# Cross-attention with two heads in 64-row halves of the array, and the value products of two key blocks issued together

### What is the reference?

```python
q = (query @ Wq.T).reshape(B, Sq, H, dk).transpose(0, 2, 1, 3)
k = (key @ Wk.T).reshape(B, Sk, H, dk).transpose(0, 2, 1, 3)
v = (value @ Wv.T).reshape(B, Sk, H, dk).transpose(0, 2, 1, 3)
scores = jnp.einsum('bhqd,bhkd->bhqk', q, k) / jnp.sqrt(jnp.float32(dk))
scores = jnp.where(causal[None, None], scores, jnp.float32(-1000000000.0))
p = jax.nn.softmax(scores, axis=-1)
x = jnp.einsum('bhqk,bhkd->bhqd', p, v)
```

### What was edited?

Two heads lie side by side, one in rows 0 to 63 of the array and one in rows 64 to 127. The six products of parts become a lead stack of three (48 rows, and the two rows of the maxima) and a fine stack of three (48 rows); the scores of a head are two accumulated products. Units take the lead stack only, for two heads at once, into two banks; one reduce covers both. PSUM is dealt out anew: three single banks for scores instead of two pairs, two pairs of banks for units instead of three single ones. The exponential goes head by head, and the value products of two steps are issued one after the other. The stacks are loaded by twice as many transfers. Not shown: the rows of ones come from DRAM, and GpSimd builds a second triangle and a turned identity, each used in its halves, for the mask of the units.

```diff
-Q_PARTS = (0, 0, 0, 1, 1, 2)
-K_PARTS = (0, 1, 2, 0, 1, 0)
-STACK = len(Q_PARTS) * DK
+LEAD_TERMS = ((0, 0), (1, 0), (0, 1))
+FINE_TERMS = ((0, 2), (1, 1), (2, 0))
+STACK = len(LEAD_TERMS) * DK
+PAIRS2 = GH // 2
+ROWS2 = 64
...
-UNITS = [[(i, h, k, min(CH, min(P * (i + 1), S_CTX) - k)) for i in range(TPC * c, TPC * (c + 1)) for h in range(GH)
+UNITS = [[(i, h, k, min(CH, min(P * (i + 1), S_CTX) - k)) for i in range(TPC * c, TPC * (c + 1)) for h in range(PAIRS2)
...
-        return UNITS[CHUNKS[x[1]][1]][x[2]][3] + 64 if x[0] == "unit" else 600
+        return 2 * UNITS[CHUNKS[x[1]][1]][x[2]][3] + 96 if x[0] == "unit" else 600
...
 def key_stack(sp, m, g):
-    for r, part in enumerate(K_PARTS):
-        sp.dma_start(m.ks[r * DK:(r + 1) * DK, g % 2, :].rearrange("k (h t) -> k h t", h=GH),
-                     m.k2_parts[part, g * GH:(g + 1) * GH, :, 0:KT].rearrange("h k t -> k h t")
-                     ).then_inc(m.s_stack[g % 2], 16)
+    for terms, stack in ((LEAD_TERMS, m.ks), (FINE_TERMS, m.kf)):
+        for r, (_, part) in enumerate(terms):
+            heads = m.k2_parts[part, g * GH:(g + 1) * GH, :, 0:KT].rearrange("(m e) k t -> e k m t", e=2)
+            for e in range(2):
+                sp.dma_start(stack[e * ROWS2 + r * DK:e * ROWS2 + (r + 1) * DK, g % 2, :]
+                             .rearrange("k (m t) -> k m t", m=PAIRS2), heads[e]).then_inc(m.s_stack[g % 2], 16)
 def query_stack(sp, m, g, first, end, sem):
-    for r, part in enumerate(Q_PARTS):
-        sp.dma_start(m.qs[r * DK:(r + 1) * DK, g % 2, :].rearrange("k (h t) -> k h t", h=GH)[:, :, first:end],
-                     m.q2_parts[part, g * GH:(g + 1) * GH, :, first:end].rearrange("h k t -> k h t")
-                     ).then_inc(sem, 16)
+    for terms, stack in ((LEAD_TERMS, m.qs), (FINE_TERMS, m.qf)):
+        for r, (part, _) in enumerate(terms):
+            heads = m.q2_parts[part, g * GH:(g + 1) * GH, :, first:end].rearrange("(m e) k t -> e k m t", e=2)
+            for e in range(2):
+                sp.dma_start(stack[e * ROWS2 + r * DK:e * ROWS2 + (r + 1) * DK, g % 2, :]
+                             .rearrange("k (m t) -> k m t", m=PAIRS2)[:, :, first:end], heads[e]).then_inc(sem, 16)
+
+
+TAIL_DMAS = 2 * (len(LEAD_TERMS) + len(FINE_TERMS))
+STACK_DMAS = 2 * TAIL_DMAS
...
-    PRING, RING = 4, 3
+    PRING, RING, SRING = 4, 2, 3
...
-        p_st = m.pb("p_st", [P, 2, 2, CH], F32, st)
-        p_ring = m.pb("p_ring", [P, RING, CH], F32, st)
+        p_st = m.pb("p_st", [P, SRING, CH], F32, st)
+        p_ring = m.pb("p_ring", [P, RING, 2, CH], F32, st)
...
                 def transposed_scores(n, pair):
                     _, rho, g, c, j, off = steps[n]
+                    if pair == 0 and n == 0:
+                        pe.wait_ge(m.s_ones, 16 * 4)
                     if pair == 0 and n in FIRST_OF:
-                        pe.wait_ge(s_rows[rho % 2], 16 * (rho // 2 + 1))
-                    if n >= 1:
-                        pe.wait_ge(s_exp, 2 * n + pair - 1)
-                    for h in (0, 1):
-                        hh = 2 * pair + h
-                        last = pe.matmul(p_st[0:keys[j], pair, h, off:CH],
-                                         ks[:, g % 2, hh * KT + j * P:hh * KT + j * P + keys[j]],
-                                         qs[:, g % 2, hh * T + c * CH + off:hh * T + (c + 1) * CH],
-                                         start=True, stop=True)
-                    last.then_inc(s_st, 1)
+                        pe.wait_ge(s_rows[rho % 2], 32 * (rho // 2 + 1))
+                    for e in range(2):
+                        x = GH * n + 2 * pair + e
+                        if x >= SRING:
+                            pe.wait_ge(s_exp, x - SRING + 1)
+                    kcols = slice(pair * KT + j * P, pair * KT + j * P + keys[j])
+                    qcols = slice(pair * T + c * CH + off, pair * T + (c + 1) * CH)
+                    for e in range(2):
+                        x = GH * n + 2 * pair + e
+                        pe.matmul(p_st[0:keys[j], x % SRING, off:CH],
+                                  ks[e * ROWS2:e * ROWS2 + STACK + 2, g % 2, kcols],
+                                  qs[e * ROWS2:e * ROWS2 + STACK + 2, g % 2, qcols], start=True, stop=False)
+                    for e in range(2):
+                        x = GH * n + 2 * pair + e
+                        pe.matmul(p_st[0:keys[j], x % SRING, off:CH],
+                                  kf[e * ROWS2:e * ROWS2 + STACK, g % 2, kcols],
+                                  qf[e * ROWS2:e * ROWS2 + STACK, g % 2, qcols],
+                                  start=False, stop=True).then_inc(s_st, 1)
                 def values(n):
                     _, rho, g, c, j, off = steps[n]
@@ -767,35 +796,41 @@
                     if n in diagonal:
                         pe.wait_ge(s_mask, diagonal.index(n) + 1)
                     else:
-                        pe.wait_ge(s_exp, 2 * n + 2)
+                        pe.wait_ge(s_exp, GH * (n + 1))
                     for hh in range(GH):
                         last = pe.matmul(p_acc[32 * hh:32 * hh + 32, off:CH], vg[0:keys[j], g % 2, j, hh, :],
                                          pw[0:keys[j], n % PRING, hh, off:CH], start=(j == 0), stop=(n in LAST_OF))
                     last.then_inc(s_pv, 1)
-                def unit(bank, rho, u):
+                def unit(banks, rho, u):
                     g, c = CHUNKS[rho]
-                    i, h, k0, w = UNITS[c][u]
+                    i, pair, k0, w = UNITS[c][u]
                     if u == 0:
-                        pe.wait_ge(m.s_stack[g % 2], 16 * 2 * len(Q_PARTS) * (g // 2 + 1))
+                        pe.wait_ge(m.s_stack[g % 2], 16 * STACK_DMAS * (g // 2 + 1))
                         if g == 0 and c == NC // 2:
-                            pe.wait_ge(m.s_tail, 16 * len(Q_PARTS))
+                            pe.wait_ge(m.s_tail, 16 * TAIL_DMAS)
                     diag = k0 <= i * P < k0 + w
-                    last = pe.matmul(bank[:, 0:w], qs[0:STACK, g % 2, h * T + i * P:h * T + (i + 1) * P],
-                                     ks[0:STACK, g % 2, h * KT + k0:h * KT + k0 + w], start=True, stop=not diag)
+                    for e in range(2):
+                        last = pe.matmul(banks[:, e, 0:w],
+                                         qs[e * ROWS2:e * ROWS2 + STACK, g % 2, pair * T + i * P:pair * T + (i + 1) * P],
+                                         ks[e * ROWS2:e * ROWS2 + STACK, g % 2, pair * KT + k0:pair * KT + k0 + w],
+                                         start=True, stop=not diag)
                     if diag:
-                        last = pe.matmul(bank[:, i * P - k0:w], m.identb[:], m.mask[:, 0:w - (i * P - k0)],
-                                         start=False, stop=True)
+                        for part, (eye, tri) in enumerate(((m.identb, m.mask), (m.eye_turned, m.mask_turned))):
+                            for e in range(2):
+                                rows = slice(e * ROWS2, (e + 1) * ROWS2)
+                                last = pe.matmul(banks[:, e, i * P - k0:w], eye[rows, :],
+                                                 tri[rows, 0:w - (i * P - k0)], start=False, stop=(part == 1))
                     return last
...
-                        bank = p_ring[:, e % RING, :]
+                        bank = p_ring[:, e % RING, 0, :]
                         if e >= RING:
                             pe.wait_ge(s_taken, e - RING + 1)
                         if kind == "unit":
-                            last = unit(bank, *what)
+                            last = unit(p_ring[:, e % RING], *what)
...
+                held = []
                 for place in range(3):
                     ring(-1, place)
                 for n in range(NSTEP + 2):
@@ -813,7 +849,11 @@
                             transposed_scores(n, pair)
                         ring(n, pair)
                     if 1 <= n <= NSTEP:
-                        values(n - 1)
+                        held.append(n - 1)
+                        if len(held) == 2 or n - 1 in LAST_OF:
+                            for step in held:
+                                values(step)
+                            held.clear()
...
-                        a.wait_ge(s_st, 2 * n + pair + 1)
-                        a.activation(pw[0:keys[j], n % PRING, 2 * pair:2 * pair + 2, off:CH],
-                                     p_st[0:keys[j], pair, :, off:CH], ACT.Exp, scale=1.0 / 4.0).then_inc(s_exp, 1)
+                    for h in range(GH):
+                        x = GH * n + h
+                        a.wait_ge(s_st, x + 1)
+                        a.activation(pw[0:keys[j], n % PRING, h, off:CH], p_st[0:keys[j], x % SRING, off:CH],
+                                     ACT.Exp, scale=1.0 / 4.0).then_inc(s_exp, 1)
...
+                mx_pairs = mx_part[:].rearrange("p (m e a) n -> p m e a n", e=2, a=TPC)
...
```

(92 more changed lines are left out.)

### What does the profiler show before the change?

The page is one execution under the profiler, slowest core; times in us unless marked ns, Lnnn a source line. Parts: engine busy times, 40 slices in busy tenths (PEclk is TensorE's granted clock), DMA queues, the critical chain, the costliest instruction groups (busy, mean ns, idle before and its releaser), DMA issues. The chain is left out here.

```text
span 1216.5 us, 22468 instructions
## 1 busy us (share of the span) xinstructions
PE 1110.0 (91%) x8285; PEld 698.6 (57%) x8286; DVE 763.1 (63%) x1506; ACT 478.2 (39%) x664; POOL 306.3 (25%) x192
## 2 busy tenths in 40 slices
PE   3789999998859999999999999988999999999992
PEld 1456777676522333334333333267988888888881
DVE  5645544555849988888888887047645444444454
ACT  2333443343321566666666666833112211221120
POOL 2208999920400100100010010023630000000046
PEclk9899999999976999999999999987999999999996
DMA  6056777710283500610250000013951111111124
GB/s 201 1 198 208 240 243 244 239 69 2 100 177 52 68 2 2 75 21 2 35 62 2 1 2 1 1 69 148 425 183 51 44 51 43 52 44 51 36 83 143
DMA packets 59516, 111.70 MB, mean 92 GB/s; under 512 B 6013, under 2 KB 47934, under 8 KB 55998
## 3 DMA queue, kind: packets, MB, share of 16 engines
q1 hardware_dynamic: 56382, 102.46, 29.4%
q0 software_dynamic: 3072, 8.39, 2.1%
HBM read 66.40 MB, written 44.43 MB: 91 GB/s over the span
## 5 line engine op out<-in xcount | busy, mean ns | idle before, releaser
L868 DVE TENSOR_REDUCE mx_part<-p_ring 128x1 f32<-128x512 f32 (+4 forms) x640 | 333.8, 578 | 49.7 <-PE p_ring L784 31.8
L839 ACT ACTIVATE pw<-p_st 128x1024 f32<-128x1024 f32 (+4 forms) x296 | 258.0, 919 | 165.6 <-PE p_st L755 164.8
L784 PE MATMUL p_ring<-ks,qs 96*128 96x512 bf16 (+4 forms) x640 | 201.1, 355 | 22.5 <-DMA qs<-q_parts 13.8
L784 PEld LDWEIGHTS p_ring<-ks,qs 96*128 96x128 bf16 x640 | 58.9, 98 | 190.6 <-DVE mx_part L868 138.7
L755 PE MATMUL p_st<-qs,ks 98*128 98x512 bf16 (+4 forms) x592 | 158.5, 355 | 1.6 <-ACT pw L839 0.9
L772 PE MATMUL p_acc<-pw,vg 128*32 128x512 f32 (+4 forms) x1184 | 142.4, 553 | 2.5 <-POOL pw L854 2.0
L1433 ACT ACTIVATE h<-p_h 128x1024 f32<-128x1024 f32 x52 | 53.2, 1023 | 230.8 <-PE p_h L1047 230.8
L854 POOL TENSOR_SCALAR_AFFINE_SELECT pw<-pw 128x512 f32<-128x512 f32 (+1 forms) x52 | 33.0, 634 | 402.4 <-ACT pw L839 402.4
L1047 PE MATMUL p_h<-xT,w_sb 128*128 128x256 bf16 x1104 | 124.6, 273 | 1.4 <-DVE xT L1445 0.4
L1060 PE MATMUL p_y<-w_sb,xhl 128*128 x1104 | 124.3, 273 | 0.0
L1047 PEld LDWEIGHTS p_h<-xT,w_sb 128*128 x1104 | 106.8, 98 | 16.9 <-issue 4.0
(11 more groups left out here) (158 smaller groups left out, 1291.7 us busy)
## 6 DMA issues: line engine op xcount, KB each, us to landing
w_img<-whl SPq DMA_DIRECT2D x18, 1024.0 KB, 4.9
w_sb<-w_img SPq DMA_DIRECT2D x8, 2048.0 KB, 25.1
w<-in_L_ffn_routed_up SPq DMA_DIRECT2D x8, 1024.0 KB, 6.9
w<-in_L_ffn_routed_down SPq DMA_DIRECT2D x8, 1024.0 KB, 7.5
xb<-x_slots SPq DMA_DIRECT2D x26, 256.0 KB, 2.7
x_slots<-zeros SPq DMA_DIRECT2D x23, 256.0 KB, 3.3
y_slots<-ysb SPq DMA_DIRECT2D x23, 256.0 KB, 2.2
ks<-k_parts SPq DMA_DIRECT2D x24, 208.0 KB, 7.8
```

The lines of the kernel that those rows point to most:

```text
L784: last = pe.matmul(bank[:, 0:w], qs[0:STACK, g % 2, h * T + i * P:h * T + (i + 1) * P], ks[0:STACK, g % 2, h * KT + k0:h * KT + k0 + w], s ...
L839: a.activation(pw[0:keys[j], n % PRING, 2 * pair:2 * pair + 2, off:CH], p_st[0:keys[j], pair, :, off:CH], ACT.Exp, scale=1.0 / 4.0).then_i ...
L868: v.reduce_max(mx_part[:, h * TPC + i % TPC, k0 // CH:k0 // CH + 1], bank[:, 0:w], AX_X).then_inc(s_taken, 1)
```

### How long did it take before?

| | |
|---|---|
| median of 3 (lowest, highest) | 1221.04 us (1220.87, 1222.23) |
| the profiled execution: time, span | 1218.35 us, 1216.5 us |
| busy over the span | TensorE 1110.0 us, VectorE 763.1, ScalarE 478.2, GpSimd 306.3 |
| busy in 450 to 500 us | TensorE 49.82 us, VectorE 43.26, ScalarE 33.24 |
| granted clock there, and in 360 to 400 us | 1.00, 0.67 of full speed |
| reduces of the units (L868) | 640, 333.8 us busy |
| exponentials (L839) | 296, 258.0 us busy |

### What did the forecast say?

The loop through three score banks, with joined values in it, was taken to set the pace: steps of 381 plus 86 us, 467 against 406, with 10 to 20 us of stalls, plus 75: 1296 us, range 1250 to 1350.

### Did it help?

New time over old: 1.101, so slower.

The changed kernel takes 1344.22 us (median of four, 1337.2 to 1351.38) against 1221.18 us for the kernel before, again a median of four: the ratio is 1.101, interval 1.092 to 1.109. The forecast was 1296 us, 1250 to 1350. The execution that left the trace took 1351.38 us.

A forecast was written before the change was run, and what follows sets the result against it.

The forecast's parts named there:

- the loop through the score banks: Score stage: with three banks, a pair's scores wait for the previous pair's first exponential, about 1.32 us a pair.
- the values stand in the loop: Score stage: joined values, about 1.85 us, delay the next scores from 1.32 to near 2.85, adding 1.5 us to two steps.
- full step: One full-width step of the score stage: 3.4 us forecast, so 381 us for 112 of them.
- shorter ones: The 36 steps of the score stage that are not full: an estimated 2.4 us each, 86 us together.
- the stalls of the units' ring: Units' ring of two in the score stage: its stalls should add some 10 to 20 us more.
- the 477 to 487 of the forecast: Forecast stage length in us: steps of 467 us plus 10 to 20 us of stalls at the units' ring.
- the halves overlap: Array halves: two heads' half-height score products run at once, about 0.60 us a pair; without overlap the time passes 1380 us.
- loading is no cost: Loading of the stacks: twice the transfers were forecast to cost little.
- VectorE's saving: Unit reduces: joining 640 into 320 longer ones cuts VectorE's 333.8 us to an estimated 290.

### Why the direction was right and the size too small

**The cause.** The kernel lost 123 us because the scores went from four PSUM banks to three, which leaves one pair of heads in flight, and because the value products of two key blocks were joined; the two make each other worse, in steps where TensorE's granted clock is lower. The split of the scores over two halves of the array costs nothing. The four combinations on the changed kernel, each with its ratio to the kernel before in the same session:

| | values of each step alone | values of two steps joined |
|---|---|---|
| four score banks, three for the units | 1215.36 us, 0.997 | 1256.68 us, 1.031 |
| three score banks, four for the units | 1280.94 us, 1.051 | 1344.22 us, 1.101 (the change) |

Three banks instead of four (with the units in two pairs of banks instead of three single ones) cost 66 us where values go singly, joined values 41 us with four banks; together they cost 129 us, 22 more than their sum.

**Right: the loop through the score banks.** The forecast was that a pair's scores must wait for the first exponential of the pair just before, 1.32 us a pair. The trace shows 1.37 us: exponential 0.594, weights at once, four half-height products and the hand-over. Three score banks put into the kernel before, with only the head-by-head exponential beside them, took it from 1218.63 to 1281.78 us with the clock at 1.00 for nearly all of the stage, and with four banks in the changed kernel TensorE's wait for ScalarE at the scores fell from 106.6 to 13.4 us. The Trainium skill, "TensorEngine Tiling (Array Packing)", section "Gotcha 1: PSUM Pressure", warns that row tiling needs more PSUM, as different row tiles write different banks. This kernel agrees: the pairs of unit banks took one bank from the scores.

**Right: the values stand in the loop.** Forecast 1.5 us more for two steps; measured 2.86 less 1.37, 1.49 us. A full step at full clock is then (3 x 1.37 + 2.86) / 2 = 3.49 us, where 3.4 was forecast; the 76 full steps that lie wholly at 1.00 have a mean of 3.49 us, and the 32 shorter ones of 2.45, where 2.4 was estimated.

**About right: the stalls of the units' ring.** It went from three banks to two pairs, and 10 to 20 us more of stalls were forecast. TensorE's waits for VectorE at the units' banks rose from 7 to 19 us.

**Left out: the clock.** The forecast summed the steps to 467 us and added these stalls, 75 us more than before in all; the kernel lost 123 us. The sum had no term for the clock, which was 1.00 before in every 10 us from 390 to 790. In the changed kernel it was not: after stretches of 1.48 and 0.98 us busy in 2 us it fell to 0.50 (1.2 GHz), where two steps' values take 3.47 us instead of 1.92. In the profiled execution 148 us of the stage ran there, 3 before. The 39 steps with a lower clock in them took 64 us more than they would at the means of the others, and without these 64 the stage would be 478 us long: the 477 to 487 of the forecast. So the loop was sized well, and the miss lies in these steps. Not all of their 64 us need be the clock's, as the waits before a fall lie in them too. Two idle products ahead of most pairs, whose results are overwritten, cut the 148 us to 41 and the time from 1344.22 to 1312.74 us, though they add work and leave the steps at full clock as long (3.52 us). At least some 31 us of the 123 are thus the clock's. The spread of the changed kernel agrees: two runs of 1337.2 us had a mean clock of 0.921 and 0.923, two of 1351.2 and 1351.4 us 0.912 and 0.911. The Trainium skill, "TensorE: Matmul & The Clock Gate", section "A second HAM failure mode: psum-queue depth-cycling", describes a kernel whose clock swings between the levels because TensorE idles shortly and often while it cycles through PSUM banks. The trace agrees that it swings where TensorE waits, and the run with idle products prices it. Waiting by itself need not bring it down for long, though: with single values TensorE waits 91.6 us for ScalarE at the scores, and the lower level lasts 34 us. What it is in the joined values that does was not shown.

That 1344.22 us still lies within 1250 to 1350 is partly luck, as the range had nothing for the clock: two of the four executions took over 1351 us.

**Missed: joining the values is dear.** The forecast priced it only as an addition to the loop. With single values in the changed kernel the time fell by 63 us. At full clock they save little: a full step takes 3.32 us instead of 3.49, about 18 us over the 111 full steps before the last. The rest is in the steps with a lower clock, as the time at that level falls from 148 to 34 us. What joining saves is small: 16 products take 1.92 us, two times 8 take 2 x 1.07, so at most 0.22 us in two steps, an estimated 16 us over 72 pairs of steps. What it does besides is to hold up scores and units for 1.9 us at a time. With four score banks and a steady clock, in the kernel before, it lost 18 us net.

The steps also take apart joining's 41 us with four banks in the changed kernel. At full clock a full step is 3.09 us long with joined values and 2.94 with single ones, about 17 us in all; the steps with a lower clock hold some 25 us more with joined values. With three banks they hold 48 more, and the difference of 23 accounts for the 22 us by which the two parts together cost more than their sum.

**Right: the halves overlap, and loading is no cost.** Two lead products take 0.39 us together, and the next begins 0.21 us behind. The stacks' doubled transfers do not delay the stage: the first scores begin at 381.0 us, before at 386.7.

**Too hopeful: VectorE's saving.** 320 reduces of up to 1024 were put at 290 us and took 313.7, against 333.8 for 640. The 640 had a mean of 578 ns, 369.9 us added up, so 36 us of them overlapped already and there was less to save than the fixed part suggested. It made no difference: VectorE stands idle for 160.9 us ahead of these reduces, and the 1215.36 us of the table are reached with 640 reduces.

### What carries over to other kernels?

Before dealing PSUM anew, write down for each ring how many whole rounds of producer and consumer are in flight; with less than two, as here, the round trip can set the pace, whatever the products themselves save. Work that is batched to save a start-up on an engine that works in order delays all that stands behind it: compare its length with the work that the consumers have in their buffers. When a change makes TensorE wait, look at the granted clock as well, step by step: here it was low mostly in the first steps of a chunk of queries and at the end of the stage.

### What did the runs show that was not expected?

Adding 440 idle products made the kernel 31 us faster, because the granted clock stayed at 1.00 for longer: time at the lower level fell from 148 to 41 us. And two parts of a change were worth 66 and 41 us one at a time, but 129 us together; the 22 us beyond their sum lie in steps with a lower clock.
